# Two-layer adaLN transformer: order of the row normalisation and of the first clearing, and how many barriers close a stage

**Trace summary.** How to read it: one execution, slowest core, us unless ns; L and a number is a source line. 1 busy time by engine, 2 the same in 40 slices (tenths; PEclk the granted TensorE clock), 3 DMA queues, 4 the chain that set the end, 5 groups by cost and what they waited for, 6 DMA issues and landing times. The chain is left out here.

```text
span 1716.4 us, 37539 instructions
## 1 busy us (share of the span) xinstructions
PE 1609.8 (94%) x12930; PEld 1390.4 (81%) x12930; DVE 1121.5 (65%) x2922; ACT 754.3 (44%) x1639; POOL 747.9 (44%) x719
## 2 busy tenths in 40 slices
PE   5699999999999999996778999999999999999896
PEld 2599999999999999984457888888888888887686
DVE  4466666666666666666664777777767777767886
ACT  3344444444444444424344454444444445444764
POOL 2255555555555555563353332222232222235465
PEclk8699999999999999998989999999999999999998
DMA  4200000000000000010101121212121212110001
GB/s 164 116 19 21 20 20 21 20 20 21 21 20 20 20 20 20 3 46 25 33 1 45 39 61 38 61 29 60 29 60 29 65 30 60 29 33 21 1 13 38
DMA packets 39308, 60.59 MB, mean 35 GB/s; under 512 B 5512, under 2 KB 27820, under 8 KB 38960
## 3 DMA queue, kind: packets, MB, share of 16 engines
q1 hardware_dynamic: 39216, 59.54, 11.8%
HBM read 40.64 MB, written 2.10 MB: 25 GB/s over the span
## 5 line engine op out<-in xcount | busy, mean ns | idle before, releaser
L2052 POOL TENSOR_TENSOR hTf<-c_v_raw,c_bv 128x512 f32<-128x512 f32 x64 | 81.1, 1267 | 442.3 <-ACT c_v_raw L1853 442.3
L1872 ACT ACTIVATE c_probs<-c_masked_scores,c_minus_max_scaled,rrms 128x256 f32<-128x256 f32 x256 | 151.1, 591 | 108.3 <-DVE c_minus_max_scaled L1996 108.1
L103 PE MATMUL a_ps<-a_w_hi,hTh 128*128 128x256 f32 x512 | 150.0, 293 | 8.1 <-POOL a_w_lo L720 8.1
L105 PE MATMUL a_ps<-a_w_hi,hTl 128*128 128x256 f32 x512 | 143.2, 280 | 0.0
L104 PE MATMUL a_ps<-a_w_lo,hTh 128*128 128x256 f32 x512 | 143.1, 280 | 0.0
L645 DVE TENSOR_TENSOR a_k<-a_ps,a_sig_kv 128x512 f32<-128x512 f32 x64 | 44.3, 692 | 149.1 <-ACT a_sig_kv L599 149.1
L599 ACT ACTIVATE a_sig_kv<-a_ps 128x512 f32<-128x512 f32 x128 | 76.6, 598 | 132.2 <-PE a_ps L105 132.2
L1792 PE MATMUL c_ps<-c_probsT,hTf 128*128 128x128 f32 x1024 | 125.2, 275 | 2.2 <-DVE c_probsT L2013 1.8
L1753 PE MATMUL c_ps<-c_kT_wrapped,c_qT 128*64 128x256 f32 x1024 | 124.6, 385 | 0.0
L1981 DVE TENSOR_TENSOR c_attnT_lo<-c_ps,c_attnT_hi 128x512 fp32r<-128x512 f32 x64 | 44.3, 692 | 120.8 <-ACT c_attnT_hi L1890 120.8
L1792 PEld LDWEIGHTS c_ps<-c_probsT,hTf 128*128 128x128 f32 x1024 | 119.5, 191 | 2.9 <-DVE c_probsT L2013 2.2
(11 more groups left out here) (384 smaller groups left out, 5135.6 us busy)
## 6 DMA issues: line engine op xcount, KB each, us to landing
hTf<-hTf SPq DMA_DIRECT2D x96, 128.0 KB, 2.3
w_landing<-in_w SPq DMA_DIRECT2D x16, 512.0 KB, 3.2
then_keys_norm_and_first<-in_w SPq DMA_DIRECT2D x16, 384.0 KB, 3.6
then_keys_norm_and_first<-in_wqk SPq DMA_DIRECT2D x2, 2056.0 KB, 10.5
hTf<-hTf SPq DMA_DIRECT2D x64, 64.0 KB, 2.1
BR<-in_wmod SPq DMA_DIRECT2D x2, 1536.0 KB, 9.9
then_keys_norm_and_first<-in_w_ffn SPq DMA_DIRECT2D x16, 192.0 KB, 2.5
wo_landing<-in_wo SPq DMA_DIRECT2D x16, 128.5 KB, 2.1
```

The source lines that it names most:

```text
L103: pe.matmul(out, lh, rh, start=start, stop=False)
L105: return pe.matmul(out, ll, rh, start=False, stop=stop)
L1872: act.activation(pr[:, t, :], Sm[:, t, :], ACT.Exp, bias=nmq[:, t:t + 1], scale=rr[:, 2, b * T + t:b * T + t + 1], accum_out=den[:, r, t:t ...
L2052: pool.tensor_tensor(v[:, b % 2, 2 * r:2 * r + 2], v0[:], bcast(bv[:], 1, 2), ALU.add).then_inc(s_v, 1)
```

**Starting point.**

| what | value |
|---|---|
| time, median of 3 runs | 1716.25 us (1716.15 to 1719.06) |
| the profiled execution's own time | 1718.17 us |
| its span in the profile | 1716.4 us |
| TensorE matmuls busy | 1609.8 us (94%) |
| VectorE, ScalarE, GpSimd busy | 65%, 44%, 44% |
| first feature activation of ScalarE (L368) starts | 29.65 us |
| last features' low part (L378) ends; second layer's modT copy (L184) starts | 41.79 us; 41.70 us |
| last copy of the spread rows (L266) ends | 59.60 us |
| first matmul of the second stage (L103) starts | 67.03 us |
| granted TensorE clock in 23 to 27, 27 to 33, 33 to 40, 46 to 59, 67 to 72, 72 to 80 us | 0.50, 0.62, 1.00, 0.50, 0.50, 0.97 |
| wait of GpSimd ahead of the decayed keys (L743) for VectorE's keys | 79.2 us in 44 waits |
| wait of GpSimd ahead of the decayed queries (L748) for VectorE's queries | 80.8 us in 49 waits |

**Computes.**

```python
x = L0_attn_hidden_states                                   # (4, 512, 256)
mod = (_silu(L0_c) @ L0_wmod).reshape(L0_c.shape[0], 6, 1, -1)
sa, ca, ga, sb, cb, gb = (mod[:, i] for i in range(6))
ga = (2 * (ga >= 0) - 1) * jnp.maximum(jnp.abs(ga), 0.25)   # gb likewise
h = _layernorm(x, axis=-1) * (1 + ca) + sa
x = x + ga * _L0_attn_ref(h, ...)      # decay attention: 32 heads of 64, gated, RMS norm, output projection
h = _layernorm(x, axis=-1) * (1 + cb) + sb
x = x + gb * _L0_ffn_ref(h, ...)       # four recurrent steps on the last token, broadcast back
mod = (_silu(L1_c) @ L1_wmod).reshape(L1_c.shape[0], 6, 1, -1)
...                                    # the second layer in the same form:
x = x + ga * _L1_attn_ref(h, ...)      # 16 heads of 128 over 16 sequence shifts
x = x + gb * _L1_ffn_ref(h, ...)       # ternary weights, silu(gate) * up, RMS norm
```

**Patch.** ScalarE normalises the rows of batch 0 where it did; those of batches 1 and 2 come after the second and third modulation copy of layer 0, and those of batch 3 after the first feature activation. Semaphores are still cleared by each call of `sems`, but one barrier closes each stage, and one the program. GpSimd computes the low halves of the first weights and the first decayed keys and queries before it clears `sqacc`.

```diff
@@ sems
     got = [nc.alloc_semaphore(n) for n in names]
-
-    def give_back():
-        nc.clear_and_free_semaphores(got)
-        nc.all_engine_barrier()
-    ctx.callback(give_back)
+    ctx.callback(nc.clear_and_free_semaphores, got)
     return got
@@ modulation, block.scalar
         for n in range(3):
             act.wait_ge(s_mod, n + 1)
             act.copy(m4[:, n * 512:(n + 1) * 512], ps[0:B, bank_of[n], :]).then_inc(s_rows, 1)
+            if l == 0 and n > 0:
+                g["rows_of_batch"](act, n)
@@ normalise
+    def rows_of_batch(act, b):
+        act.wait_ge(s_nm, b + 1)
+        for t in range(b * T, b * T + T):
+            act.activation(xn[:, t, :], x[:, t, :], ACT.Identity, bias=nm[:, t:t + 1],
+                           scale=rs[:, t:t + 1]).then_inc(s_xn, 1)
+    g["rows_of_batch"] = rows_of_batch
+
     @block.scalar
     def _(act):
-        for b in range(B):
-            act.wait_ge(s_nm, b + 1)
-            for t in range(b * T, b * T + T):
-                act.activation(xn[:, t, :], x[:, t, :], ACT.Identity, bias=nm[:, t:t + 1],
-                               scale=rs[:, t:t + 1]).then_inc(s_xn, 1)
+        rows_of_batch(act, 0)
@@ to_features, block.scalar
             act.activation(hTf[:, 0, batch(b)], ps[:, (b * KT) % (KT * slots), :], ACT.Identity,
                            bias=modT[:, shift, b:b + 1], scale=modT[:, shift + 2, b:b + 1]).then_inc(s_ha, 1)
+            if b == 0:
+                g["rows_of_batch"](act, 3)
@@ decay_attention, block.gpsimd
+        stage(0)
+        decays(0, 0, 0)
         pool.memset(sqacc[:], 0.0).then_inc(s_zsq, 1)
         pool.wait_ge(s_zsq, 1)
-        stage(0)
-        decays(0, 0, 0)
         over(nc.gpsimd, N, lambda h: [step(h, b) for b in range(B)])
@@ build
     with ExitStack() as ctx:
+        ctx.callback(nc.all_engine_barrier)
@@ build, run
             with ExitStack() as stack:
+                stack.callback(nc.all_engine_barrier)
                 with nc.Block() as block:
```

**Effect.** The kernel now needs 0.72% less time.

The changed kernel takes 1704.77 us (median of 4 runs, 1703.78 to 1705.41), the kernel before 1716.24 us beside it (4 runs, 1716.15 to 1719.06): 11.5 us less, ratio 0.9928 with a 95% interval of 0.9916 to 0.9940, which is 10.3 to 14.4 us. The two traces lie further apart, 1716.4 and 1702.6 us, 13.8 us; where the rest comes from is a question for the experiments.

A forecast was written before the change was run, and what follows sets the result against it. TensorE, busy 94% of the span and nearly without a break from the second stage on, passes on time saved ahead of it; 6.3 + 3.7 + 1.2 = 11.2 us gained, so 1705.1 us, range 1700.5 to 1710.5.

The forecast's parts named there:

- the normalisation: First stage: modulation copies ahead of row activations bring the first feature activation near 22 us instead of 29.65; gain 6.3 us.
- the barriers: Stage and program ends: clears stay, 0.3 us of each is barrier; seven, one and five go, gain 3.7 us.
- the clearing: Second stage's start: the 1.80 us memset no longer precedes the low halves and is absorbed before later decays; gain 1.2 us.
- The deduction of 0.7 us: Second layer's matmuls, 5.31 us at full clock, might partly run at half clock after the looser stretch; 0.7 us off.
- batch 3's row activations: First stage: these four activations (2 us) delay the second batch's features, leaving about 7 us where the first layer's features end.
- The rival: Clock stays 0.50 (5.3 us), memset costs TensorE 1.8, barriers' cost lies in clears, later low-clock stretch: about 1720 us; slower 0.02.

**Why the prediction was right, and where two of its terms were not.**

**The main cause.** The kernel is faster because ScalarE no longer normalises twelve tiles ahead of the first modulation copies. In the trace of the full change the first stage's work ends 8.28 us sooner (51.32 instead of 59.60 us), the largest part of the 12.8 us that the traces give to the three parts. With that order alone changed the kernel took 1708.67 us against 1717.1 beside it (8.4 us less) and against 1714.85 in ten further runs of the unchanged kernel (6.2 us less). TensorE is busy for nearly all of what follows, so the gain reaches the end: the last additions to `x` come 12.9 us sooner, no stage having given anything back.

**The sum.** Forecast were 1705.1 us, from gains of 6.3 us for the normalisation, 3.7 for the barriers and 1.2 for the clearing; measured were 1704.77. The agreement to 0.3 us is in part luck. The traces give 8.3 for the normalisation, 3.3 for the barriers (2.2 after the first stage, 0.9 at the program's end, 0.2 between) and 1.2 for the clearing: 12.8 us, 1.6 more than the sum forecast. The spans of the two traces, 1716.4 and 1702.6 us, differ by 13.8; the other 1.0 us lies in stretches whose code the change leaves alone, 0.4 of it in the first 24 matmuls of the second stage, which ran longer at the low clock before. The medians differ by only 11.5 us, mostly because the traced execution of the kernel before lay 1.9 us above its median. Medians cannot settle the last microsecond: those of one and the same kernel were 1717.1 and 1714.85 us.

**The normalisation, forecast 6.3 us, was 8.3.** Three things went into the term. The first feature activation was put near 22 us and came at 21.37, which is 0.6 us. The deduction of 0.7 us for a low clock in the second layer's matmuls was not needed: they took 5.31 us before and after. The third is a step whose mechanism failed: batch 3's row activations, 2.06 us ahead of the second batch's features, were to delay what follows, so that of 7.65 us about 7 remained. They delayed it by nothing: the first feature activation and the stage's last copy both came 8.28 us sooner. This is the timeline of before, where GpSimd takes the first low part (L396) and VectorE casts the second batch (L386):

```profile
32.21 2.36 POOL L396 TENSOR_TENSOR hTl<-hTf,hTh 128x1024 fp32r<-128x1024 f32 x1 [11.58 <-DVE hTh L386]
...
32.95 2.17 DVE L386 CAST hTh<-hTf 128x1024 fp32r<-128x1024 f32 x1
```

this the same place in the full change:

```profile
23.93 2.36 POOL L399 TENSOR_TENSOR hTl<-hTf,hTh 128x1024 fp32r<-128x1024 f32 x1 [3.29 <-DVE hTh L389]
24.02 1.48 ACT L369 ACTIVATE hTf<-n_t_ps,modT 128x512 f32<-128x512 f32 x2
24.81 2.03 DVE L389 CAST hTh<-hTf 128x1024 fp32r<-128x1024 f32 x1
```

and this with the normalisation alone changed:

```profile
22.88 2.36 POOL L402 TENSOR_TENSOR hTl<-hTf,hTh 128x1024 fp32r<-128x1024 f32 x1 [2.10 <-DVE hTh L392]
...
24.61 1.17 DVE L392 CAST hTh<-hTf 128x1024 fp32r<-128x1024 f32 x1 [0.98 <-ACT hTf L372]
```

A cast that overlaps nothing takes 0.69 us. This one takes 2.17, 2.03 or 1.17 us, and ends 0.55, 0.55 or 0.54 us after GpSimd's subtraction, whenever it began. So its end goes with the end of GpSimd's 2.36 us, and ScalarE's detour fits beneath them: in the third trace VectorE waits 0.98 us for ScalarE's late features and still ends its cast 0.54 us after GpSimd. The next pair of the full change repeats it, and shows an operation that is not held:

```profile
28.43 3.26 POOL L399 TENSOR_TENSOR hTl<-hTf,hTh 128x1024 fp32r<-128x1024 f32 x1 [2.14 <-DVE hTh L389]
29.41 0.81 DVE L385 TENSOR_SCALAR hTf<-n_t_ps,modT 128x512 f32<-128x512 f32 x1
30.31 1.93 DVE L389 CAST hTh<-hTf 128x1024 fp32r<-128x1024 f32 x1
```

This cast again ends 0.55 us after GpSimd (32.24 and 31.69 us), while the feature operation, which reads PSUM and runs wholly beneath the subtraction, takes the 0.81 us that it takes without one. The Trainium skill, "SBUF — State Buffer", section "SBUF: two separate sides", says that VectorE (in a two-port mode, or with two inputs in SBUF against a GpSimd operation that reads SBUF) and GpSimd take one pair of ports as an exclusive lock: whichever starts first has it for its whole instruction and the other "fully blocks". These traces agree, if the cast runs in such a mode, which no run here shows: the cast that starts second ends a fixed 0.54 to 0.55 us behind the subtraction. No run moved the subtraction away, so the mechanism is argued from these coincidences and not shown; that the detour cost nothing is shown.

**The barriers, forecast 3.7 us, were 3.2 to 3.3.** The price of one was estimated at 0.3 us everywhere. At the first stage's end seven cost 2.19 us (4.24 less 2.05), 0.31 us each; the one between later stages cost 0.23 us (TensorE's wait there fell from 2.16 to 1.93 us). At the program's end five cost 0.8 to 0.9 us (7.2 less 6.3 or 6.4), 0.17 us each. The clears of the kernel before show why the two ends differ, first those after the first stage, then those at the program's end:

```profile
L94 POOLq EVENT_SEMAPHORE_RANGE_CLEAR  x8: 45/64/94, 59.9 to 63.5; - x8
...
L94 POOLq EVENT_SEMAPHORE_RANGE_CLEAR  x7: 44/67/113, 1713.4 to 1716.0; - x7
```

With a barrier behind each, the clears start 0.51 us apart after the first stage and 0.43 us apart at the end; with the barriers gone they start 0.2 and 0.3 us apart. Splitting the pair by one figure was the error, small here.

**The clearing, forecast 1.2 us, was 1.2.** With it alone the first matmul came 2.02 us after the first cast instead of 3.19. The memset at its new place held nobody, as was argued from GpSimd's usual slack: TensorE's other waits in the second stage stayed at 1.6, 0.7 and 0.2 us.

**The rival.** The forecast's way to a slower kernel asked for a low clock in the second layer's matmuls, a wait of TensorE behind the moved memset, the barriers' cost in the clears that stay, and a later stretch at the low clock. None came: 5.31 us for those matmuls, no new wait, 3.2 to 3.3 us saved though the clears stayed, and a mean granted clock of 0.975 against 0.970.

**What to carry to other kernels.**

In a stage where one engine's program lists a long independent job ahead of a short one that heads a chain through three engines, put the short one first and fill its waits with the long job; the gain is how much sooner the chain's last engine ends, here 8.3 us for the moving of twelve activations. Before charging a detour to the path, look at what else holds the consumer at that point: here the detour lay beneath another engine's longer operation and cost nothing. And where a part is worth one or two microseconds, compare durations between fixed points of the traces; medians of identical code were 2.3 us apart here.

**What the runs showed of the hardware that was not expected.**

The moment at which TensorE's clock rises from 1.2 to 2.4 GHz differs between executions of the same code. The first stage is the same in four of the traces: the kernel before, its repetition, and the kernels with only the clearing or only the barriers changed. In 31 to 33 us its granted clock was 0.85, 0.71, 0.68 and 0.50, and the second layer's matmuls began at 33.99, 34.17, 34.38 and 35.10 us. It cost the stage little: its last copy ended between 59.60 and 59.87 us in all four. The two traces with the new order differ too: the twelve modulation matmuls took 6.74 us in the full change and 7.68 us with the normalisation alone, and the transposes behind them ran at 0.50 in the one and at 0.97 in the other. The first 24 matmuls of the second stage, whose data and order no part of the change touches, took 5.29 us in both traces of the kernel before and 4.56 to 4.90 us in the four changed kernels, which reach them at other times. The Trainium skill, "TensorE: Matmul & The Clock Gate", section "What's actually happening", says that the transition point varies, since it depends on where the first matmul falls in a window that runs freely. That it varies, these traces agree; on what it depends, no run here shows.

In 9.0 to 15.5 us the granted clock of before reads 1.00, while the weight loads ahead of its modulation matmuls started 0.86 us apart, as at 0.50 between 23 and 27 us; in 33 to 40 us, at 1.00, they started 0.43 us apart. So the reading of the clock before its first recorded change was wrong here, and the spacing of equal matmuls tells the level.
